# A transformer block on one core: constant column alone set, Wv and rope tables on other queues, biases in three loads, identity and mask copies later, order table re-laid

## Chip, core and metric

The kernel runs on one core of a Trainium2 chip. The metric is the device time of one execution in microseconds (us); the median of three runs stands for a kernel.

## What is computed

One block over 1024 rows of 256 elements, all in float32: layer norm, attention with 16 heads of width 16, rotary embedding and a causal mask, then a gated feed-forward part whose weights are rounded to an 8-bit float.

```python
x = x + attn(layernorm(x), Wq, bq, Wk, bk, Wv, bv, Wo, bo)
#   xq, xk, xv = x @ W.T + b;  xq, xk = rope(xq), rope(xk)
#   softmax(xq xk / 4, causal) @ xv @ Wo.T + bo
x = x + ffn(layernorm(x), gate_w, up_w, down_w, gate_scale, up_scale, down_scale)
#   silu((x @ f8(gate_w)) * gate_scale) * ((x @ f8(up_w)) * up_scale) -> (. @ f8(down_w)) * down_scale
```

## The kernel before

The rows are eight tiles of 128 (t = 0 to 7), in two chunks of four. The program is a list of named steps with a number. `plan_steps` describes each step (its engine, an assumed length, what it comes after, how many PSUM banks it takes), and `Plan.solve` lays them out in one order per engine. Two tables of numbers steer that order: `PATIENCE` says how long an engine may let a ready step wait for a more urgent one, `FAVOUR` adds to the urgency of each kind of step in eight sections of its numbers. `build` then writes each engine's program in that order, with a semaphore wait ahead of each step. So a number in a table changes only the order of steps (and the banks that they use), never their count.

The steps of the first part, for each tile: `stats`, `mean`, `eps` (VectorE, L941 to L949), `power` (GpSimd, L750) and `xn` (VectorE, L954) are the layer norm; `turn_xn` (TensorE, L1163) transposes it, `xn_copy` (ScalarE, L863) and `xn_low` (VectorE, L962) take its high and low halves out of PSUM; `qk` (L1171), `qk_low` (L1176, and L1180 for the bias) and `v` (L1186, L1188) are the projections; `qk_copy` (ScalarE, L853) and `v_copy` (L857) take them out. `rope` (GpSimd, L767 and L771) and `rope_cos` (VectorE, L979) multiply with the tables, `rope_sum` (VectorE, L989) adds, `high` (L870) and `low` (L776) or `low_dve` (L993) split, `turn_stack` (TensorE, L1197) transposes into the stacks, and `stack_act` (L874) or `stack_dve` (L996) copies them.

The weights are turned as well: `turn_w` 0 to 3 (TensorE, L1156) for Wq, Wk, Wv and Wo, `w_copy` (ScalarE, L840), `w_low` (VectorE, L958). The first `qk` needs `w_low 1`, the first `v` needs `w_low 2`. `bias_high` (ScalarE, two casts at L845) and `bias_low` (VectorE, L971) prepare the biases for the product at L1180. On TensorE some matmuls on zeros stand between the first steps (`WARM_UP`, L1144).

Attention goes in eight units (two chunks by four groups of four heads) and twice over the scores. First `set_mask` (L1210) and `max` (L1226) on TensorE give scores, of which `taken` (VectorE, L1028) takes the row maxima, in 6 or 14 pieces a unit; `neg`, `shift` (L1234), `shift_copy` (L889) and the load `shift_in` put them below the stack. Then `score` (L1246), `exp` (ScalarE, L883), `mask` (GpSimd, L799), `pv` (L1263), `o_copy`, `turn_o` (L1269) and `norm` (L1050). The matrix `v_ones` holds v with a column of ones behind each head, whose product is the sum of the exponentials. Behind it come `turn_attn`, `project` (L1285), the second layer norm, and the feed-forward part: `gate` and `up` (L1303), `tanh`, `gated`, `fuse`, `fh`, `fl`, `down` (L1314), `scaled`, `out`, `store`. Between them GpSimd and VectorE round the weights in 14 pieces (`raw`, `exponent`, `magic`, `round`, `check`, `rounded`).

Loads are issued by SyncE (L683 to L707) and ScalarE (L818 to L823, and the rope tables at L658), each in the order in which they stand. SyncE begins with x of tile 0, Wq, x of tile 1, x of tiles 2 and 3, x of tiles 4 to 7, the mask in three pieces, the second half of the two rope tables, Wo. ScalarE begins with the identity, Wk, the biases in six pieces of one row, Wv, the first half of the rope tables.

## Time and profile before

| | us |
|---|---|
| median of three runs | 227.06 |
| lowest and highest | 226.72, 227.51 |
| the profiled execution | 227.67 |
| its span in the profile | 225.9 |
| TensorE busy | 206.1 (91%) |
| VectorE busy | 178.8 (79%) |
| ScalarE busy | 142.7 (63%) |
| GpSimd busy | 122.7 (54%) |

The profile is of one execution. Its span is the stretch from the first to the last instruction; the profiled execution's own time is 1.8 us longer. In the rows PE is TensorE's matmuls, PEld its weight loads, DVE VectorE, ACT ScalarE, POOL GpSimd; a q behind a name (SPq, ACTq) is the engine's sequencer, which issues loads. L12 is line 12 of the kernel. A granted clock of 1.00 is 2.4 GHz, 0.50 is 1.2 GHz. Ends of matmuls are modelled, so a busy TensorE need not be one at its peak.

### The profile page before, as it was taken

How to read it: one execution, taken by the hardware profiler on the slowest of the kernel's cores; microseconds unless marked ns; L12 is line 12 of the kernel's file. 1: busy time of each engine (PE TensorE's matmuls, PEld its weight loads, DVE VectorE, ACT ScalarE, POOL GpSimd, SP SyncE). 2: the span in 40 equal slices, each digit the busy share in tenths (PEclk: the TensorE clock that was granted, in tenths of full speed). 3: DMA queues.
4: the chain of work that ended last, by engine and by line, in shares of the span. 5: the costliest groups of instructions: out<-in, count | busy, mean ns of one | idle time of the engine just before them, and what ended most of it. 6: DMA issues, size and time to landing. Idle time of an engine off the chain costs nothing.

```text
span 225.9 us, 4561 instructions
## 1 busy us (share of the span) xinstructions
PE 206.1 (91%) x1584; PEld 128.3 (57%) x1584; DVE 178.8 (79%) x311; ACT 142.7 (63%) x233; POOL 122.7 (54%) x147
## 2 busy tenths in 40 slices
PE   7799999999889988999889999899999999999970
PEld 2488778767535534544334444453353589888960
DVE  6869994799996999999998998899364189846711
ACT  2746779654544686676775678688899653554420
POOL 3159978901112479787185106646758335266654
PEclk9999999999967999999999999999999999999995
DMA  5910000000200000111101100011020000001002
GB/s 191 270 16 4 0 1 3 0 0 5 73 0 4 3 3 1 39 38 36 39 0 38 38 0 6 5 44 42 8 51 1 0 3 0 0 0 61 34 0 93
DMA packets 9825, 6.51 MB, mean 29 GB/s; under 512 B 4231, under 2 KB 9741, under 8 KB 9805
## 3 DMA queue, kind: packets, MB, share of 16 engines
q1 hardware_dynamic: 8048, 5.58, 8.9%
q10 hardware_dynamic: 1756, 0.66, 1.1%
q8 instruction: 13, 0.21, 0.4%
q14 instruction: 8, 0.06, 0.1%
HBM read 5.06 MB, written 1.05 MB: 27 GB/s over the span
## 4 chain that ended last, share of the span: by engine, by line
PE 47%; DVE 29%; POOL 8%; issue 7%; DMA 3%; ACT 3%; ACTq 1%; POOLq 1%; DVEq 0%
DVE maxes L1028 21%; PE ps L1263 10%; PE ps L1303 10%; PE ps L1246 7%; POOL qk_sin L771 5%; PE ps L1226 4%; PE ps L1314 3%; PE ps L1285 3%; DMA w_in<-in_L_attn_Wv_dram 3%; PE ps L1171 2%; PE ps L1197 2%; PE ps L1234 2%; DVE w_work L1003 1%; DVE w_work L1009 1%; ACT probs L883 1%
## 5 line engine op out<-in xcount | busy, mean ns | idle before, releaser
L883 ACT ACTIVATE probs<-ps 128x1024 f32<-128x1024 f32 (+3 forms) x96 | 74.4, 814 | 26.2 <-PE ps L1246 22.6
L1028 DVE TENSOR_REDUCE maxes<-ps 128x2 f32<-128x1024 f32 (+2 forms) x80 | 85.4, 1111 | 5.5 <-PE ps L1226 5.1
L1263 PE MATMUL ps<-probs,v_ones 128*32 128x512 f32 (+3 forms) x384 | 42.0, 514 | 0.1
L1246 PE MATMUL ps<-q_stack,k_stack 50*128 50x512 f32 (+3 forms) x192 | 38.3, 403 | 4.0 <-DVE maxes L1028 2.6
L1226 PE MATMUL ps<-k_stack,q_stack 48*128 48x512 f32 (+3 forms) x192 | 37.8, 411 | 1.6 <-DVE maxes L1028 0.7
L799 POOL TENSOR_SCALAR_AFFINE_SELECT probs<-probs 128x512 f32<-128x512 f32 x32 | 20.5, 642 | 30.6 <-ACT probs L883 30.3
L1246 PEld LDWEIGHTS ps<-q_stack,k_stack 50*128 50x128 f32 x192 | 19.0, 185 | 27.5 <-ACT probs L883 15.4
L1226 PEld LDWEIGHTS ps<-k_stack,q_stack 48*128 48x128 f32 x192 | 18.5, 190 | 12.1 <-ACT probs L883 4.5
L807 POOL TENSOR_TENSOR fl<-fuse,fh 128x512 fp32r<-128x512 f32 x12 | 15.4, 1287 | 14.4 <-ACT fh L920 14.4
L1197 PE MATMUL ps<-ident_sb,parts 128*128 128x128 f32 x128 | 19.5, 278 | 0.1
L771 POOL TENSOR_TENSOR qk_sin<-w_work,sin_sb 128x256 f32<-128x256 f32 x16 | 17.5, 1121 | 3.6 <-ACT w_work L853 3.6
L782 POOL TENSOR_TENSOR w_work<-w_work 128x384 f32<-128x384 f32 (+1 forms) x14 | 12.5, 891 | 9.8 <-DVE w_work L1009 9.8
L1210 PE MATMUL ps<-mask_bf,ident_bf 64*128 64x128 bf16 (+1 forms) x192 | 15.8, 240 | 2.1 <-DVE maxes L1028 1.8
L1197 PEld LDWEIGHTS ps<-ident_sb,parts 128*128 128x128 f32 x128 | 14.6, 141 | 3.5 <-issue 1.1
L1263 PEld LDWEIGHTS ps<-probs,v_ones 128*32 128x32 f32 x384 | 7.9, 109 | 11.5 <-issue 7.2
L914 ACT ACTIVATE tanh_sb<-ps,half_gate 128x512 f32<-128x512 f32 x12 | 8.3, 691 | 9.2 <-PE ps L1303 8.7
L1210 PEld LDWEIGHTS ps<-mask_bf,ident_bf 64*128 64x128 bf16 x192 | 6.2, 94 | 13.4 <-DVE maxes L1028 6.2
L784 POOL TENSOR_TENSOR w_work<-w_work 128x384 f32<-128x384 f32 (+1 forms) x14 | 12.6, 901 | 1.1
L1314 PE MATMUL ps<-w_down,fh 128*128 128x256 f32 x48 | 12.2, 288 | 1.0 <-POOL fl L807 1.0
L920 ACT CAST fh<-fuse 128x512 fp32r<-128x512 f32 x12 | 7.5, 624 | 7.6 <-PE ps L1314 5.5
L874 ACT CAST k_stack<-ps 128x512 fp32r<-128x512 f32 x16 | 9.3, 586 | 4.5 <-PE ps L1197 4.3
L1314 PE MATMUL ps<-w_down,fl 128*128 128x256 f32 x48 | 11.9, 281 | 0.0
(109 smaller groups left out, 377.9 us busy)
## 6 DMA issues: line engine op xcount, KB each, us to landing
out_dram<-out_sb SPq DMA_DIRECT2D x4, 256.0 KB, 2.1
w_work<-in_L_ffn_gate_w_dram SPq DMA_DIRECT2D x4, 192.0 KB, 2.3
w_work<-in_L_ffn_up_w_dram SPq DMA_DIRECT2D x4, 192.0 KB, 2.3
w_work<-in_L_ffn_down_w_dram SPq DMA_DIRECT2D x6, 128.0 KB, 2.0
x_sb<-in_L_attn_x_dram SPq DMA_DIRECT2D x1, 512.0 KB, 5.8
x_sb<-in_L_attn_x_dram SPq DMA_DIRECT2D x2, 128.0 KB, 3.3
w_in<-in_L_attn_Wk_dram ACTq DMA_DIRECT2D x1, 256.0 KB, 4.2
w_in<-in_L_attn_Wq_dram SPq DMA_DIRECT2D x1, 256.0 KB, 3.9
```

What stands on the lines that cost most here:

```text
L771: last = nc.gpsimd.tensor_tensor(o[:, :, :, a], v[:, :, :, 1 - a], s[:, :, a].unsqueeze(1).to_broadcast([P, 2 * H, D // 2]), ALU.mult)
L799: nc.gpsimd.affine_select(out=block_, in_=block_, compare_op=ALU.is_ge, fill=0.0, base=0, pattern=[[0, G], [1, P]], channel_multiplier=-1) ...
L807: nc.gpsimd.tensor_tensor(fl[:, n % 2, :], fuse[:, n % 2, :], fh[:, n % 2, :].bitcast(fp32), ALU.subtract).then_inc(fl_ready, 1)
L883: nc.scalar.activation(probs[:, k % PROBS, 2 * pair:2 * pair + 2, q0:C], ps[:, b0:b1 + 1:b1 - b0, q0:C], ACT.Exp, scale=SCALE).then_inc(ex ...
L1028: nc.vector.reduce_max(maxes[:, u % 2, k0 // C, col:col + 2 * ni].rearrange("p (i b) -> p b i", b=2), ps[:, bank:bank + 2, 0:ni * w].rearr ...
L1197: last = nc.tensor.transpose(ps[:, bank[0], h * P:(h + 1) * P], parts[:, t % 2, b // 2, 2 * i:2 * i + 2, :].rearrange("p h r -> p (h r)"). ...
L1210: nc.tensor.matmul(ps[:, o, 0:ni * w].rearrange("p (i w) -> p i w", i=ni)[:, :, w - P:w], ident_bf[mine, s, :], mask_bf[mine, s, :].unsque ...
L1226: last = nc.tensor.matmul(ps[:, bank[a], i * w:(i + 1) * w], half(q_stack, g, h, STACK)[:, t * P:(t + 1) * P], half(k_stack, g, h, STACK)[ ...
L1246: last = nc.tensor.matmul(ps[:, bank[i], q0:C], half(k_stack, g, h, ROWS)[:, j * P:(j + 1) * P], half(q_stack, g, h, ROWS)[:, c * C + q0:( ...
L1263: last = nc.tensor.matmul(ps[32 * h:32 * h + 32, o, q0:C], v_ones[:, j, (g * G + h) * (D + 1):(g * G + h) * (D + 1) + 32], probs[:, k % PR ...
L1303: last = nc.tensor.matmul(ps[:, bank[0], :], w[:, k, it * P:(it + 1) * P], xs[:, k, :], start=(k == 0 and a == 0), stop=(k == EK - 1 and a ...
L1314: last = nc.tensor.matmul(ps[:, o[i // 2], (i % 2) * E:(i % 2 + 1) * E], fs[:, n % 2, i * P:(i + 1) * P], w_down[:, it, :], start=(it == 0 ...
```

## The change

- `v_ones` is no longer filled with ones from end to end (2296 columns); the columns of ones alone are set, and the 15 columns behind the last head.
- Wv is loaded by SyncE, ahead of x of tiles 4 to 7, in place of by ScalarE. The first half of the rope tables is loaded by SyncE too, behind the mask.
- The six bias loads of one row each become three of two rows each.
- The casts that make the bf16 identity, on ScalarE, are now a part of the step `mask_copy`.
- Of sixteen matmuls on zeros none is added; they stand in other places (`WARM_UP`).
- The assumed arrivals, the assumed lengths of `bias_high` and `mask_copy`, and both tables have other numbers. Of the tables one line of each stands here, as the numbers tell a reader nothing; all lines of `FAVOUR` differ.

```diff
--- before.py
+++ after.py
@@ -24,87 +24,88 @@
 PATIENCE = {
-    'gpsimd': 1500, 'scalar': 200, 'stay': 500, 'sync': 400, 'tensor': 100, 'vector': 100,
+    'gpsimd': 400, 'scalar': 50, 'stay': 0, 'sync': 100, 'tensor': 100, 'vector': 100,
 }
...
-    'power': (0, 150, 0, 0, 0, 0, 1000, 6000),
...
+    'power': (-40000, 80000, 300, 5000, 5000, 5000, 5000, -20000),
...
@@ -115,7 +116,7 @@
 COS_BY_DVE = [0, 2, 3, 6]
 LOW_BY_DVE = [0, 1, 2, 3]
 
-WARM_UP = {("turn_w", 0): 8, ("turn_w", 1): 1, ("turn_xn", 1): 5, ("qk", 0): 2}
+WARM_UP = {("turn_w", 0): 8, ("turn_w", 1): 2, ("turn_w", 2): 4, ("qk", 0): 2}
 
 
 MAX_AHEAD = 3
@@ -301,8 +302,8 @@
 
     all_stacks = [by_stack(n) for n in range(4 * T)]
 
-    arrivals = {"x_in": [3250, 5400, 6500, 6500, 9500, 9500, 9500, 9500], "w_in": [4950, 5500, 7600, 13000],
-                "bias_in": [6000], "rope_in": [9800, 12500], "bo_in": [14500], "mask_in": [11000]}
+    arrivals = {"x_in": [3250, 5700, 7000, 7000, 9900, 9900, 9900, 9900], "w_in": [5200, 6000, 8100, 13500],
+                "bias_in": [5000], "rope_in": [10500, 13000], "bo_in": [15000], "mask_in": [11000]}
     for kind, times in arrivals.items():
         for n, (before, ns) in enumerate(zip([0] + times, times)):
             p.add((kind, n), f"dma_{kind}{n}", float(ns - before))
@@ -310,7 +311,7 @@
         p.add(("turn_w", i), "tensor", 437.0, [("w_in", i)], banks=1)
         p.add(("w_copy", i), "scalar", 483.0, [("turn_w", i)])
         p.add(("w_low", i), "vector", 599.0, [("w_copy", i)], frees=("turn_w", i))
-    p.add(("bias_high", 0), "scalar", 1400.0, [("bias_in", 0)])
+    p.add(("bias_high", 0), "scalar", 1660.0, [("bias_in", 0)])
     p.add(("bias_low", 0), "vector", 860.0, [("bias_high", 0)])
     for t in range(T):
         p.add(("stats", t), "vector", 333.0, [("x_in", t), at("mean", t - 2)])
@@ -347,7 +348,7 @@
         p.add(("bo", t), "gpsimd", 690.0, [("turn_stack", 4 * T - 1), ("bo_in", 0)])
     N = len(weight_pieces)
     p.add(("rounding_begins", 0), "clock", ROUND_AT)
-    p.add(("mask_copy", 0), "scalar", 300.0, [("mask_in", 0)])
+    p.add(("mask_copy", 0), "scalar", 1000.0, [("mask_in", 0)])
     for n in range(N):
         wide = weight_pieces[n][0] < 2
         p.add(("raw", n), "sync", 420.0, [at("rounded", n - 2), ("rounding_begins", 0), ("rope", T - 1), ("rope_cos", COS_BY_DVE[-1]),
@@ -691,14 +692,16 @@
             load_w(0)
             load_x(1)
             load_x(2)
+            load_w(2)
             load_x(3)
 
             sp.dma_start(causal_sb[:, 0, :], causal[:, C - P:C]).then_inc(mask_in, 16)
             for b in range(2):
                 sp.dma_start(causal_sb[HALF * b:HALF * (b + 1), 1, :],
                              causal[HALF * (1 - b):HALF * (2 - b), C - P:C]).then_inc(mask_in, 16)
-            for table, sb_table in ((cos_t, cos_sb), (sin_t, sin_sb)):
-                load_rope(sp, table, sb_table, 1)
+            for c in range(NC):
+                for table, sb_table in ((cos_t, cos_sb), (sin_t, sin_sb)):
+                    load_rope(sp, table, sb_table, c)
             load_w(3)
             sp.dma_start(bo_bc[:, :], bo.rearrange("(a n) -> a n", a=1).to_broadcast([P, E])).then_inc(bo_in, 16)
             sp.dma_start(down_bc[:, :], down_scale.rearrange("(a n) -> a n", a=1).to_broadcast([P, E])).then_inc(scale_in, 16)
@@ -818,28 +821,25 @@
             act.dma_start(ident_sb[:, :], ident).then_inc(ident_in, 16)
             act.dma_start(w_in[:, 1, :, :], Wk.rearrange("(b p) e -> p b e", p=P)).then_inc(qkv_w_in[1], 16)
             for i, b in enumerate((bq, bk, bv)):
-                for r in BIAS_ROWS:
-                    act.dma_start(bias_raw[r:r + 1, i * E:(i + 1) * E], b.rearrange("(a n) -> a n", a=1)).then_inc(bias_in, 16)
-            act.dma_start(w_in[:, 2, :, :], Wv.rearrange("(b p) e -> p b e", p=P)).then_inc(qkv_w_in[2], 16)
+                act.dma_start(bias_raw[BIAS_ROWS[0]:BIAS_ROWS[1] + 1:BIAS_ROWS[1] - BIAS_ROWS[0], i * E:(i + 1) * E],
+                              b.rearrange("(a n) -> a n", a=1).to_broadcast([2, E])).then_inc(bias_in, 16)
             act.wait_ge(warm_set, 1)
             nc.scalar.activation(exp_of_zero[:, :], warm[0:1, 0:1], ACT.Exp)
-            for table, sb_table in ((cos_t, cos_sb), (sin_t, sin_sb)):
-                load_rope(act, table, sb_table, 0)
-            act.wait_ge(ident_in, 16)
-            nc.scalar.copy(ident_bf[:, 0, :], ident_sb[:, :])
-            for b in range(2):
-                last = nc.scalar.copy(ident_bf[:, 1, HALF * b:HALF * (b + 1)], ident_sb[:, HALF * (1 - b):HALF * (2 - b)])
-            last.then_inc(ident_ready, 1)
             for step in order["scalar"]:
                 kind, n = step[:2]
                 if kind == "mask_copy":
+                    act.wait_ge(ident_in, 16)
+                    nc.scalar.copy(ident_bf[:, 0, :], ident_sb[:, :])
+                    for b in range(2):
+                        last = nc.scalar.copy(ident_bf[:, 1, HALF * b:HALF * (b + 1)], ident_sb[:, HALF * (1 - b):HALF * (2 - b)])
+                    last.then_inc(ident_ready, 1)
                     act.wait_ge(mask_in, 48)
                     nc.scalar.copy(mask_bf[:, :, :], causal_sb).then_inc(mask_set, 1)
                 elif kind == "w_copy":
                     act.wait_ge(w_turned, n + 1)
                     nc.scalar.copy(weights_of(n, 0), turned_weights(n)).then_inc(w_copied, 1)
                 elif kind == "bias_high":
-                    act.wait_ge(bias_in, 96)
+                    act.wait_ge(bias_in, 48)
                     act.wait_ge(ones_set, 1)
                     for r, dst in zip(BIAS_ROWS, (bias_rows, bias_cut)):
                         last = nc.scalar.copy(dst[r:r + 1, :], bias_raw[r:r + 1, :])
@@ -931,7 +931,8 @@
 
             nc.vector.memset(ones[:, :].bitcast(fp32), 1.0)
             nc.vector.memset(bias_rows[:, :].bitcast(fp32), 0.0).then_inc(ones_set, 1)
-            nc.vector.memset(v_ones[:, :, :], 1.0).then_inc(v_pads_set, 1)
+            nc.vector.memset(v_ones[:, :, 0:H * (D + 1)].rearrange("p t (h r) -> p t h r", r=D + 1)[:, :, :, D:D + 1], 1.0)
+            nc.vector.memset(v_ones[:, :, H * (D + 1):], 1.0).then_inc(v_pads_set, 1)
             for step in order["vector"]:
                 kind, n = step[:2]
                 if kind == "stats":
```

On ScalarE the rows at the start of its work, before the change (from the first activation on; the two loads are of the rope tables):

```order
8 L825 ACTIVATE exp_of_zero<-probs 1x1
9 L658 DMA cos_sb<-in_cos_dram 128x4x16
10 L658 DMA sin_sb<-in_sin_dram 128x4x16
11 L829 CAST ident_bf<-ident_sb 128x128
12 L831 CAST ident_bf<-ident_sb 128x64 x2
13 L840 CAST w_t<-ps 128x2x256 x2
14 L863 CAST xn_t<-ps 128x256
15 L845 CAST bias_rows<-probs 1x768
16 L845 CAST probs<-probs 1x768
17 L863 CAST xn_t<-ps 128x256
18 L840 CAST w_t<-ps 128x2x256
19 L837 CAST mask_bf<-probs 128x256
```

And the same place after the change:

```order
7 L827 ACTIVATE exp_of_zero<-probs 1x1
8 L845 CAST bias_rows<-probs 1x768
9 L845 CAST probs<-probs 1x768
10 L863 CAST xn_t<-ps 128x256
11 L840 CAST w_t<-ps 128x2x256 x3
12 L863 CAST xn_t<-ps 128x256
13 L832 CAST ident_bf<-ident_sb 128x128
14 L834 CAST ident_bf<-ident_sb 128x64 x2
15 L837 CAST mask_bf<-probs 128x256
16 L853 COPY w_work<-ps 128x512
```

The two bias casts (`bias_high`) are first now, ahead of every weight copy; the identity's casts have moved from before the weight copies to before the mask's.

On TensorE the rows from `turn_w 1` to the first projections, before (`ps<-ident_sb,w_in` turns a weight, `ps<-probs` are matmuls on zeros, `ps<-ident_sb,w_work` turns a tile of x):

```order
5 L1156 MATMUL ps<-ident_sb,w_in 128x128 x4
6 L1144 MATMUL ps<-probs 128x512 x5
7 L1163 MATMUL ps<-ident_sb,w_work 128x128 x2
8 L1156 MATMUL ps<-ident_sb,w_in 128x128 x4
9 L1144 MATMUL ps<-probs 128x512 x2
10 L1171 MATMUL ps<-w_t,xn_t 128x512 x8
11 L1176 MATMUL ps<-w_t,xn_t 128x512 x2
12 L1180 MATMUL ps<-bias_rows,ones 128x512
```

And after:

```order
5 L1157 MATMUL ps<-ident_sb,w_in 128x128 x4
6 L1145 MATMUL ps<-probs 128x512 x4
7 L1157 MATMUL ps<-ident_sb,w_in 128x128 x4
8 L1164 MATMUL ps<-ident_sb,w_work 128x128 x2
9 L1145 MATMUL ps<-probs 128x512 x2
10 L1172 MATMUL ps<-w_t,xn_t 128x512 x4
11 L1177 MATMUL ps<-w_t,xn_t 128x512 x2
12 L1181 MATMUL ps<-bias_rows,ones 128x512
```

`turn_w 2` (Wv) stands before `turn_xn 1` now, and `qk_low 0` with its bias product follows on `qk 0` alone, where it followed on `qk 0` and `qk 1`.

On VectorE the rows around the first row maxima (`maxes<-ps`), before:

```order
60 L989 TENSOR_TENSOR qk_rot<-qk_cos,qk_sin 128x512
61 L979 TENSOR_TENSOR qk_cos<-w_work,cos_sb 128x512
62 L989 TENSOR_TENSOR qk_rot<-qk_cos,qk_sin 128x512
63 L1028 TENSOR_REDUCE maxes<-ps 128x2x2 x2
64 L1028 TENSOR_REDUCE maxes<-ps 128x2 x4
65 L1028 TENSOR_REDUCE maxes<-ps 128x2x2 x2
```

And after:

```order
61 L980 TENSOR_TENSOR qk_cos<-w_work,cos_sb 128x512
62 L990 TENSOR_TENSOR qk_rot<-qk_cos,qk_sin 128x512
63 L963 TENSOR_TENSOR xn_t<-ps,xn_t 128x256
64 L1029 TENSOR_REDUCE maxes<-ps 128x2x2 x2
65 L1029 TENSOR_REDUCE maxes<-ps 128x2
66 L990 TENSOR_TENSOR qk_rot<-qk_cos,qk_sin 128x512
67 L1029 TENSOR_REDUCE maxes<-ps 128x2 x3
68 L990 TENSOR_TENSOR qk_rot<-qk_cos,qk_sin 128x512
```

Before, seven of the eight `rope_sum` (L989) stand ahead of the first maximum; after, six do (L990), and the seventh and eighth stand three and six maxima in.

## Rows read from the trace of the kernel before

**Rows 1.** Windows: length, PE, PEld, DVE, ACT, POOL busy us, granted clock, DMA.
```profile
0.00:10.90 10.90, 7.66 (x33) 3.86 (x33) 7.98 (x18) 5.39 (x12) 2.82 (x11) 1.00 0.88 227
10.90:42.70 31.80, 30.78 (x212) 26.41 (x212) 24.77 (x51) 23.31 (x49) 26.38 (x26) 1.00 0.05 9
42.70:64.00 21.30, 19.20 (x202) 12.95 (x200) 21.23 (x28) 11.90 (x20) 4.71 (x5) 1.00 0.06 21
64.00:71.00 7.00, 6.77 (x35) 2.55 (x36) 6.12 (x9) 1.84 (x4) 1.90 (x2) 0.51 0.01 2
71.00:120.00 49.00, 45.13 (x397) 22.80 (x399) 45.78 (x64) 35.61 (x53) 31.50 (x40) 1.00 0.06 19
120.00:178.90 58.90, 56.84 (x483) 25.39 (x475) 45.03 (x88) 46.06 (x66) 32.64 (x45) 1.00 0.08 22
178.90:225.90 47.00, 39.69 (x236) 34.35 (x236) 27.88 (x59) 18.54 (x33) 22.80 (x20) 0.95 0.07 23
```

**Rows 2.** Chain of waits, first 15 us: start, length, what.
```profile
3.83 6.21 DMA w_in<-in_L_attn_Wv_dram
10.18 0.63 PE ps L1156 x4
...
13.78 0.60 ACT w_work L853
...
14.51 2.11 POOL qk_sin L771 x2
```

**Rows 3.** Timeline of TensorE, the first `qk` matmuls.
```profile
10.89 2.18 PE L1171 MATMUL ps<-w_t,xn_t 128*128 128x512 f32 x8
```

**Rows 4.** Timeline of VectorE: start, busy us, line, tile [idle before, releaser].
```profile
0.90 0.17 DVE L932 MEMSET ones<- 128x128 f32 x1 [0.90 <-PEq L1344]
...
2.30 1.97 DVE L934 MEMSET v_ones<- 128x2296 f32 x1 [0.43 <-issue]
4.19 0.37 DVE L941 BATCH_NORM_STATS2 stats<-x_sb 128x6 f32<-128x256 f32 x1
...
8.59 0.68 DVE L958 TENSOR_TENSOR w_t<-ps,w_t 128x512 fp32r<-128x512 f32 x1
...
9.80 0.95 DVE L971 TENSOR_TENSOR bias_rows<-probs 1x768 fp32r<-1x768 f32 x1 [0.20 <-ACT probs L845]
...
41.08 1.66 DVE L989 TENSOR_TENSOR qk_rot<-qk_cos,qk_sin 128x512 f32<-128x512 f32 x1 [2.93 <-POOL parts L776]
42.66 2.67 DVE L1028 TENSOR_REDUCE maxes<-ps 128x4 f32<-128x512 f32 x3
```

**Rows 5.** Timeline of GpSimd, its two gaps between ropes.
```profile
33.11 1.28 POOL L767 TENSOR_TENSOR qk_cos<-w_work,cos_sb 128x512 f32<-128x512 f32 x1 [1.14 <-ACT w_work L853]
...
37.50 2.21 POOL L771 TENSOR_TENSOR qk_sin<-w_work,sin_sb 128x256 f32<-128x256 f32 x2 [1.02 <-ACT w_work L853]
```

**Rows 6.** DMA issues: KB each, median us from issue to landing.
```profile
w_in<-in_L_attn_Wk_dram ACTq DMA_DIRECT2D x1, 256.0 KB, 4.2
...
ident_sb<-in_ident_dram ACTq DMA_DIRECT2D x1, 64.0 KB, 2.7
...
sin_sb<-in_sin_dram SPq DMA_DIRECT2D x1, 32.0 KB, 5.7
```

**Rows 7.** Timeline of ScalarE and of SyncE's queue at the start.
```profile
1.71 1.49 SPq L683 DMA_DIRECT2D x_sb<-in_L_attn_x_dram  x3
...
5.67 0.28 ACT L829 CAST ident_bf<-ident_sb 128x128 bf16<-128x128 f32 x1
5.86 0.39 ACT L831 CAST ident_bf<-ident_sb 128x64 bf16<-128x64 f32 x2
...
8.10 0.83 ACT L845 CAST bias_rows<-probs 1x768 fp32r<-1x768 f32 x1
...
11.46 0.41 ACT L837 CAST mask_bf<-probs 128x256 bf16<-128x256 f32 x1
```

**Rows 8.** Waits of VectorE: who for whom, us in total, times, longest.
```profile
DVE maxes L1028 <- PE ps L1226: 5.1, 10, 2.3
```

142 lines of the change are left out of this document (71 added, 71 removed), and 14 rows, old and new, of the table FAVOUR.

## Prediction, made before the result was known

> **What bounds the kernel now.** I read the windows by stage first [rows 1], since one busy share would mix stages with different limits. TensorE is the engine that is nearly always occupied: of the 31.8 us from 10.9 to 42.7 it is busy 30.78, and of the 58.9 us from 120 to 178.9 it is busy 56.84. The matmuls of the program are the same before and after, so the end can only come earlier by the time in which TensorE stands still or runs at its lower clock. That is, by stretch: 3.24 us up to 10.9; 1.02 us up to 42.7; 2.10 us up to 64; a stretch of 7 us with a granted clock of 0.51, that is 1.2 GHz instead of 2.4; 3.87 us from there to 120; 2.1 us to 178.9; 7.3 us in the last 47, most of them at the very end, where only the output is left. From 42.7 to 120 VectorE is busy too (21.23 of 21.30, then 45.78 of 49.00 us): it takes the row maxima, and the chain runs through them. So this part has two limits at once, and a lead counts there in so far as both engines have it.
>
> The chain of waits [rows 2] shows how the first 15 us go. Wv is issued at 3.83 us and lands 6.21 us later; its transposes come at 10.18, only then the first `qk` matmuls at 10.89 [rows 3], the first `qk_copy` at 13.78 and the first rope product at 14.51. VectorE's timeline [rows 4] shows that this is one wait and not several: the low halves of Wk are ready at 8.59 + 0.68 = 9.27, so without Wv standing ahead on TensorE the first `qk` could begin there. The same rows show the other gap: VectorE waits 2.93 us for GpSimd before 41.08, and takes the first maximum at 42.66. GpSimd itself has two gaps there, 1.14 and 1.02 us, both waiting for a `qk_copy` [rows 5].
>
> **The change part by part.**
>
> *The constant column.* The memset of 2296 columns takes 1.97 us and ends at 4.27; one of 128 columns takes 0.17 [rows 4]. The two that replace it write 128 and 120 columns, so 0.34 us: 1.6 us less on VectorE. The first statistics begin at 4.19, as it ends. What lands first is x: how early is not shown, the shortest flight in the rows is 2.7 us [rows 6], so 0.80 + 2.7 = 3.5. So `stats 0` and `xn 0` come up to 0.7 us earlier. That is hidden: Wq's transposes stand ahead of `turn_xn 0` on TensorE. I put 0 in the sum (0 to 0.7).
>
> *Biases.* Three issues in place of six, and nothing behind them on ScalarE's queue. The three end at about 2.9 us (0.3 to 0.6 us each); the six end at 3.81, where 3.83 follows. Flights in the rows go from 2.7 to 6.2 us [rows 2, 6], so the last bias lands between 5.3 and 8.8. It stands behind Wk, which lands at 1.23 + 4.2 = 5.4, and I take 5.7. Now `bias_high` is the first step of ScalarE, so everything there queues behind it: 5.7 + 2 x 0.83 = 7.4 [rows 7]. Then `xn_copy 0` to 7.7, `w_copy 0` and `w_copy 1`, about 0.5 us apart, to 8.7.
>
> *VectorE behind it.* `bias_low` (0.95) stands ahead of `w_low 0`: 7.4 to 8.3. Then `w_low 0` (0.68), `xn 1` (0.35) and `w_low 1` (0.68) end at about 10.0. This is the new last wait of `qk 0`: it begins at 10.1 in place of 10.89. Wv is out of it. It is issued fifth on SyncE's queue, at 0.80 + 4 x 0.5 = 2.8 [rows 7]; with the longest flight of the rows, 6.2, it lands at 9.0, and its transposes (0.63) end at 9.6, inside the wait.
>
> *Order on TensorE.* The first `qk_copy` had to wait for eight matmuls of `qk 0` and `qk 1`, two of `qk_low 0` and the bias product: 13.78 - 10.89 = 2.9 us. Now it waits for four, two and one, seven in place of eleven: 2.9 x 7/11 = 1.8, so it begins at 11.9 in place of 13.78, and the first rope product at 12.6 in place of 14.51: 1.9 us earlier.
>
> *Casts of the identity and the mask.* The identity's casts, 0.28 + 0.39 = 0.67 us, move from before `w_copy 0` to before the mask's copy (0.41), and both stand between `xn_copy 1` and `qk_copy 0` now [rows 7]. ScalarE has done `xn_copy 1` by about 10.1, so they end at 11.2, and 0.7 us of waiting for TensorE is left ahead of `qk_copy 0` at 11.9: cost 0. The cover goes if the mask lands after 11.5: its last issue is the ninth, at about 5.0, and the longest flight, 6.2, gives 11.2.
>
> *Rope tables.* Both halves now follow the mask on SyncE's queue. The first half's second table is the eleventh issue, 0.80 + 10 x 0.5 = 5.8, or 6.1 with the longer issues of small pieces; from there 5.7 [rows 6] or 6.2 us give 11.5 to 12.3. Needed at 12.6: cost 0, and the cover is 0.3 to 1.1 us.
>
> *A rule against this.* The rows show that a load's flight grows with all that is in flight: Wk, issued early, takes 4.2 us, Wv 6.21, and both queues are loading then [rows 2, 6]. The Trainium skill ("DMA: Bandwidth & Descriptors", section "Issuing engines are not separate DMA queues") says the same, that the queues share the engines and moving a load only saves issue time. By that rule Wv gains only its 1.0 us of issue time, and the tables, moved back, lose more than Wv gains. It is the third rival.
>
> *Order table, projection.* On GpSimd the two `power` steps of tiles 5 and 6 come ahead of `rope 3`, where they stood behind it. So `xn 5` and `xn 6` come some 2.6 us earlier and the gaps of 1.14 and 1.02 us [rows 5] should close. On VectorE three maxima now stand ahead of `rope_sum 6`, and on TensorE `set_mask 0 0` to `max 0 2` ahead of `qk 7`. The three take 2.67 us [rows 4], which is the length of the 2.93 us gap. So VectorE's lead at the first maxima is up to 1.9 + 2.67 = 4.6 us. TensorE cannot follow that far: it was busy in all but 1.02 us of that stretch. Its lead is 0.8 (start) plus most of the 1.02, 0.8.
>
> *Maxima.* With VectorE the further ahead of the two, TensorE waits less for banks. In 42.7 to 64 it idles 2.10 and then 3.87 us to 120 [rows 1]. I take 1.3 of these 6.0: the smaller part, since VectorE stays nearly full. Bounds are 0 and 3.0, what is left of VectorE's lead.
>
> *Second half.* `gate 0` and `tanh 0` move ahead of the last products of unit 7. TensorE idles only 2.1 us between 120 and 178.9 [rows 1], so I put 0 (1 us either way). The last steps are the same on every engine.
>
> **Sum.** 0.8 + 0.8 + 1.3 = 2.9 us. The profiled execution took 227.67 with a span of 225.9, 0.6 above the median of the runs, 227.06. Span after: 223.0; median after: 227.06 - 2.9 = 224.2.
>
> **Rivals.**
> 1. *The low clock goes too.* The 7 us at 0.51 come after a stretch in which TensorE was busy 19.20 of 21.30 us [rows 1] and waited for maxima. At full clock they hold 3.4 us less of TensorE, but VectorE is full on both sides, and idles for TensorE 5.1 us in all while it takes maxima [rows 8]. About 2.3 us come back: 221.9. For it: `pv 0 0` and `pv 0 1` now come some three maxima earlier in that thin stretch. Against: the stretch is thin because VectorE is the limit, and seven maxima still stand in a row without a transpose between them.
> 2. *A second stretch at low clock.* Another 7 us at 0.51, where `turn_stack` now comes late or where the maxima of the first tiles thin TensorE out, hold 3.4 us more of it. TensorE is then the engine that is behind, so the 1.3 us of shorter waits are gone as well: 224.2 + 3.4 + 1.3 = 228.9. From 225.5, with the 1.3 gone, it is slower by over 0.3% (227.8) once the new stretch is longer than 2.3 / 0.49 = 4.7 us. For it: the present one followed on a TensorE at 90%, and maxima now begin earlier, with fewer other steps left to fill between them. Against: the same number of steps of each kind is spread over the same time.
> 3. *The loads are not faster, only reordered.* Rope tables at 13 to 13.5 and the mask after them: 0.4 to 0.9 of the start goes, and GpSimd's lead with it; 2.9 - 1.2 leaves 225.3. The page of the Trainium skill named above stands for this one. Against it: the tables have a cover of 0.3 to 1.1 us.
> 4. *Late biases.* The three new loads are the first thing that ScalarE waits for. A landing at 8.8 instead of 5.7 moves `qk 0` to 13.2, 2.3 us later than before; of the forecast's terms 0.8 + 1.3 are still won, so 227.06 + 2.3 - 2.1 = 227.3; it is slower by over 0.3% from a landing at 9.3 on. Against it: they are small, and the queue ahead of them holds only the identity and Wk.
> 5. *The new table loses in the middle what it wins at the start*: from 65 to 178 us every engine's order differs, with the same number of steps. If TensorE idles half as much again as its 3.87 + 2.1 us, 3 us go: 227.2.
>
> **How the numbers follow.** Chances: forecast 0.36, rival 1 0.20, rival 2 0.12, rival 3 0.12, rival 4 0.08, rival 5 0.12. The time is that of the first. The range takes in rival 1 with the half microsecond that the constant column may still give (221.4) and reaches up to rivals 4 and 5 with a little of their spread, 227.6; it leaves out rival 2 (0.12) and the far ends of the others. The measurement tells a change of about 0.3%, 0.7 us, from none. Faster: the forecast and rivals 1 and 3, 0.68, and a part of rival 5, 0.04: 0.72. Within 0.3%: rival 4 and a third of rival 5, 0.12. Slower: rival 2 and the last third of rival 5, 0.16.
>
> **What would show it.** First `qk` matmul at 9.5 to 10.6 and the first rope product at 12 to 13; VectorE's wait of 2.93 us gone and its first maximum by 38 us (42.66 less 1.9 of start and less that wait, 37.8); no gap of over 0.5 us on GpSimd between two ropes. TensorE idle between 42.7 and 120 at 4.7 in place of 6.0 us. The granted clock in the middle decides between forecast and rivals 1 and 2; a first `bias_rows` cast after 7 us speaks for rival 4, a rope product that waits for a load for rival 3. I am wrong if the first maximum comes early and the end does not.

## The result, and the profile after

The changed kernel takes 234.97 us (median of four runs, 233.56 to 239.57), the kernel before 226.89 in the same session: ratio 1.0333 [1.0298, 1.0369], 7.5 us slower where 2.9 us faster was forecast. The profiled execution of the changed kernel is the one of 239.57 us, which the ratio leaves out: its rows are read for what happens where, and the price of each part from the ratios of the experiments. The mean granted clock of that execution is 0.911; in the other three it is 0.942 to 0.959, so its rows show the loss at its largest.

The windows of the changed kernel, at the places of [rows 1] (length, PE, PEld, DVE, ACT, POOL busy us, granted clock, DMA):

```profile
0.00:10.90 10.90, 6.61 (x28) 3.11 (x28) 3.46 (x12) 3.54 (x6) 2.82 (x11) 1.00 0.75 202
10.90:42.70 31.80, 28.92 (x182) 24.50 (x182) 27.14 (x54) 20.82 (x47) 22.37 (x23) 0.89 0.08 17
42.70:64.00 21.30, 18.25 (x182) 13.29 (x178) 18.82 (x27) 13.57 (x23) 7.59 (x8) 0.96 0.04 11
64.00:71.00 7.00, 7.00 (x69) 3.67 (x69) 5.48 (x8) 2.21 (x5) 0.42 (x2) 0.88 0.01 4
71.00:120.00 49.00, 47.37 (x329) 23.43 (x328) 39.36 (x53) 27.95 (x46) 28.62 (x36) 0.72 0.07 19
120.00:178.90 58.90, 55.92 (x477) 26.09 (x476) 52.35 (x93) 44.27 (x61) 33.73 (x44) 1.00 0.09 25
178.90:237.80 58.90, 51.71 (x335) 38.54 (x333) 30.83 (x69) 29.17 (x51) 25.85 (x25) 0.96 0.05 19
```

Two stretches have changed. Up to 42.7 us the clock is no longer 1.00, and from 71 to 120 it is 0.72 where it was 1.00: TensorE is busy 47.37 of 49.00 us there, but at half speed for more than half of the time. A busy share alone would read this as an improvement over the 45.13 of before.

The chain of waits shows the start (compare [rows 2]; start, length, what):

```profile
3.38 5.41 DMA probs<-in_L_attn_bv_dram
8.81 0.83 ACT bias_rows L845
9.65 0.84 ACT probs L845
10.52 0.95 DVE bias_rows L972
...
12.11 0.41 DVE w_work L955
...
14.17 1.71 PE ps L1172 x4
15.88 0.85 PE ps L1177 x2
16.73 0.44 PE ps L1181
17.19 0.59 ACT w_work L853
...
17.92 2.14 POOL qk_sin L774 x2
```

The last bias lands at 8.8 us, both casts and the bias's low half follow, and only then VectorE turns to the weights: the first rope product comes at 17.92 in place of 14.51. Wv, which the chain ran through before, is out of it. TensorE's timeline shows what the wait does to its clock:

```profile
8.13 0.66 PE L1157 MATMUL ps<-ident_sb,w_in 128*128 128x128 f32 x4 [0.59 <-DMA w_in<-in_L_attn_Wv_dram]
12.65 0.66 PE L1164 MATMUL ps<-ident_sb,w_work 128*128 128x128 f32 x2 [3.87 <-DVE w_work L955]
13.11 1.06 PE L1145 MATMUL ps<-probs 128*128 128x512 bf16 x2
13.61 2.27 PE L1172 MATMUL ps<-w_t,xn_t 128*128 128x512 f32 x4
```

It idles 3.87 us, and the four projections behind that take 2.27 us, where eight took 2.18 before [rows 3]: 1.2 GHz. And at the first maxima, VectorE's timeline, as [rows 4]:

```profile
42.74 0.41 DVE L963 TENSOR_TENSOR xn_t<-ps,xn_t 128x256 fp32r<-128x256 f32 x1
43.08 2.67 DVE L1029 TENSOR_REDUCE maxes<-ps 128x4 f32<-128x512 f32 x3
45.67 0.67 DVE L990 TENSOR_TENSOR qk_rot<-qk_cos,qk_sin 128x512 f32<-128x512 f32 x1
48.72 3.22 DVE L1029 TENSOR_REDUCE maxes<-ps 128x2 f32<-128x768 f32 x3 [2.37 <-PE ps L1227]
```

The wait of 2.93 us for GpSimd ahead of the first maximum is gone; a wait of 2.37 us for TensorE stands behind the third one in its place, and the first maximum comes at 43.08 us, later than before (42.66). Who waits for whom, in total (us, times, longest; [rows 8] has 5.1):

```profile
DVE maxes L1029 <- PE ps L1227: 12.6, 14, 2.4
DVE gated L1091 <- ACT tanh_sb L914: 11.2, 7, 4.8
```

### The profile page after: what moved, and what is told of

It is laid out like the page before. It is cut to its first block, busy times and chain, and to the rows that moved or that the text cites. A ratio compares the mean times of both kernels' runs of the same rounds, so it can differ in the third digit from the quotient of the medians.

```text
span 237.8 us, 4562 instructions
## 1 busy us (share of the span) xinstructions
PE 215.8 (91%) x1584; PEld 132.6 (56%) x1584; DVE 177.4 (75%) x312; ACT 141.5 (60%) x233; POOL 121.4 (51%) x147
## 4 chain that ended last, share of the span: by engine, by line
PE 57%; DVE 17%; issue 10%; ACT 6%; POOL 3%; DMA 3%; ACTq 1%; POOLq 1%; SPq 0%; DVEq 0%
PE ps L1264 14%; PE ps L1247 10%; PE ps L1304 9%; DVE maxes L1029 7%; PE ps L1227 5%; PE ps L1315 3%; ACT probs L883 3%; PE ps L1286 3%; DMA probs<-in_L_attn_bv_dram 2%; PE ps L1270 2%; PE ps L1211 2%; PE ps L1198 2%; DVE qk_rot L990 2%; PE ps L1172 1%; DVE qk_cos L980 1%
## 5 line engine op out<-in xcount | busy, mean ns | idle before, releaser
L1264 PE MATMUL ps<-probs,v_ones 128*32 128x512 f32 (+3 forms) x384 | 46.2, 559 | 0.5 <-ACT probs L883 0.2
L1247 PE MATMUL ps<-q_stack,k_stack 50*128 50x512 f32 (+3 forms) x192 | 42.3, 448 | 4.5 <-ACT probs L883 3.2
L1247 PEld LDWEIGHTS ps<-q_stack,k_stack 50*128 50x128 f32 x192 | 20.5, 204 | 36.7 <-ACT probs L883 19.2
L1227 PEld LDWEIGHTS ps<-k_stack,q_stack 48*128 48x128 f32 x192 | 19.6, 204 | 9.1 <-issue 3.9
L774 POOL TENSOR_TENSOR qk_sin<-w_work,sin_sb 128x256 f32<-128x256 f32 x16 | 16.8, 1071 | 3.1 <-ACT w_work L853 3.1
L1211 PE MATMUL ps<-mask_bf,ident_bf 64*128 64x128 bf16 (+1 forms) x192 | 16.7, 253 | 0.6 <-DVE xn_t L963 0.5
L1091 DVE SCALAR_TENSOR_TENSOR gated<-tanh_sb,ps 128x512 f32<-128x512 f32 x12 | 8.3, 688 | 11.3 <-ACT tanh_sb L914 11.2
L1101 DVE SCALAR_TENSOR_TENSOR fuse<-gated,half_gu,ps 128x512 f32<-128x512 f32 x12 | 8.9, 744 | 5.3 <-PE ps L1304 5.0
```

Of the source, the lines that this page charges most:

```text
L774: last = nc.gpsimd.tensor_tensor(o[:, :, :, a], v[:, :, :, 1 - a], s[:, :, a].unsqueeze(1).to_broadcast([P, 2 * H, D // 2]), ALU.mult)
L1211: nc.tensor.matmul(ps[:, o, 0:ni * w].rearrange("p (i w) -> p i w", i=ni)[:, :, w - P:w], ident_bf[mine, s, :], mask_bf[mine, s, :].unsque ...
L1227: last = nc.tensor.matmul(ps[:, bank[a], i * w:(i + 1) * w], half(q_stack, g, h, STACK)[:, t * P:(t + 1) * P], half(k_stack, g, h, STACK)[ ...
L1247: last = nc.tensor.matmul(ps[:, bank[i], q0:C], half(k_stack, g, h, ROWS)[:, j * P:(j + 1) * P], half(q_stack, g, h, ROWS)[:, c * C + q0:( ...
L1264: last = nc.tensor.matmul(ps[32 * h:32 * h + 32, o, q0:C], v_ones[:, j, (g * G + h) * (D + 1):(g * G + h) * (D + 1) + 32], probs[:, k % PR ...
```

## The experiments

Two theories stood at the outset. A: the biases, late and first on ScalarE, cost the 7 us. B: the new order does, by thinning TensorE out so that its clock falls. All ratios are to the kernel before, timed on the same chip in the same session; "old order" is that of the tables before, "new loads" are Wv and the rope tables on SyncE, the biases in three loads, the constant column and the identity's casts as changed.

**The two halves of the change.** One kernel has the old tables with everything else new, the other the new tables and `WARM_UP` with everything else old:

```diff
# e1: after.py with
-FAVOUR, PATIENCE, arrivals, lengths, WARM_UP of after
+FAVOUR, PATIENCE, arrivals, lengths, WARM_UP of before
# e2: before.py with
-FAVOUR, PATIENCE, arrivals, lengths, WARM_UP of before
+FAVOUR, PATIENCE, arrivals, lengths, WARM_UP of after
```

> All edits but the order: loads, memset and the place of the identity's casts as in the changed kernel; both tables, the assumed arrivals and the matmuls on zeros as before. Theory A (the biases land at 8.8 us and stand at the head of ScalarE, which delays the start by 3 us): in the old order two weight copies stand ahead of the biases, so only some 0.7 to 1 us of the landing shows; with Wv out of the way the first rope product comes at 13.5 to 14.5 and the time is 225 to 227. Theory B (the new order costs, the loads are harmless): the same, 225 to 227. If the loads themselves are the cost, whatever the order, it is 229 or more.

> The order alone: both tables, assumed arrivals and matmuls on zeros of the changed kernel, with the loads, the memset and the identity's casts of before. Theory A: the six loads of before are seen landing for the first time, since the bias casts are first on ScalarE here too; if they land at 6 to 7 us the start is 2 us better than in the changed kernel and the time about 229 to 231. Theory B: the low clock in the middle comes with the order, so 231 to 236, with stretches below 0.7 between 80 and 120 us as in the changed kernel.

e1: 225.73 us, 0.9926 [0.9892, 0.9959], a little faster. e2: 229.55 us, 1.0088 [1.0052, 1.0124], a little slower. Most of the loss needs the new order, and the order alone is not enough: 1.0088 is far from 1.0333. It takes the new order together with the new loads. Theory B had written 231 to 236 us for e2, with a low clock between 80 and 120 us; in its profile the clock is 1.00 from 65 to 120 us.

**Where the bias steps stand.** e3 issues the three bias loads ahead of Wk. e4 leaves the loads and moves the steps:

```diff
# e3: after.py with the load of Wk behind the loop over the biases
-            act.dma_start(w_in[:, 1, :, :], Wk.rearrange("(b p) e -> p b e", p=P)).then_inc(qkv_w_in[1], 16)
             for i, b in enumerate((bq, bk, bv)):
...
+            act.dma_start(w_in[:, 1, :, :], Wk.rearrange("(b p) e -> p b e", p=P)).then_inc(qkv_w_in[1], 16)
# e4: after.py and, behind plan_steps,
+    order["scalar"].remove(("bias_high", 0))
+    order["scalar"].insert(order["scalar"].index(("w_copy", 1)) + 1, ("bias_high", 0))
+    order["vector"].remove(("bias_low", 0))
+    order["vector"].insert(order["vector"].index(("xn_low", 0)) + 1, ("bias_low", 0))
```

> The changed kernel with its three bias loads issued ahead of Wk on ScalarE's queue; nothing else differs. Theory A: if they were late because they stand behind Wk, they land by 6 us, the first rope product comes at 14 to 15 instead of 17.9 and the time falls by 3 us or more, to 231 or less; if it is their form (two rows, a stepped partition), they still land after 8 us. Theory B: the start is better and the middle still falls to the low clock, 231 to 234.

> The changed kernel with only two steps moved: the bias casts behind the second weight copy on ScalarE, the bias subtraction behind the first low half of x on VectorE. The biases still land at 8.8. Theory A: the first qk begins near 9.5 and the first rope product at 13 to 13.5, and TensorE's idle 3.9 us at 8.8 to 12.7 are gone with the low clock at 10 to 19; the time falls to 227 to 230. Theory B: the start is as good, but the low clock between 85 and 120 stays, and the time with it at 230 to 233.

e3: 232.13, 1.0220 [1.0168, 1.0273]. The biases land at 6.67, but Wk at 10.38, and the rope product comes at 16.92: one late load was exchanged for another. e4: 227.74, 1.0049 [1.0006, 1.0091]; first rope product 13.27. Two steps moved, and 6.4 of the 7.5 us are gone (1.0333 less 1.0049, by 227). So A names the largest part. The ratio of e4 stands for seven of its ten runs; the other three took 230.6 to 231.5 us, two of them at a mean clock of 0.955, so a part of the 6.4 is a fall of the clock that these seven runs were spared.

**Is that price one of the order?** e7 does to the old order what the change did: e1 with `bias_high` first on ScalarE and `bias_low` ahead of `w_low 0`.

```diff
# e7: the kernel of e1 and, behind plan_steps,
+    order["scalar"].remove(("bias_high", 0))
+    order["scalar"].insert(0, ("bias_high", 0))
+    order["vector"].remove(("bias_low", 0))
+    order["vector"].insert(order["vector"].index(("w_low", 0)), ("bias_low", 0))
```

> The kernel with the old order and the new loads (225.73 us, first rope product at 13.06), with only the two bias casts put first on ScalarE and the bias's low half ahead of the weights' on VectorE, as the changed kernel has them. Theory A (the late biases at the head of ScalarE are the main cost, whatever the rest of the order): the biases land at 8.2 to 8.8 us, the first rope product comes at 17 to 18, and the time is 225.7 plus 4.4 for the pure delay up to 225.7 plus 7.2, the amount that the same placement cost in the new order: 230.1 to 233. Theory B (only the new order makes a late start so dear): at most the pure delay, 228 to 230.

229.34, 1.0104 [1.0037, 1.0172]: by the ratios 4.0 us more than e1. In the profiles the first rope product comes at 16.17 in place of 13.06, 3.1 us later, and the span is 227.4 in place of 224.3: 3.1 longer. In the old order a late start costs about its own length. In the new one the same two steps cost 6.4 by the ratios. There the starts lie further apart too: the first rope product comes at 17.92 and 13.27, 4.65 us, since TensorE's clock falls at the start as well. That the new order makes the steps dearer than the old one does, by 2.4 us, is only just outside what the four intervals allow (2.1 us, an estimate from their widths). TensorE's timeline of e7:

```profile
7.70 0.59 PE L1148 MATMUL ps<-probs 128*128 128x512 bf16 x2
11.60 0.44 PE L1167 MATMUL ps<-ident_sb,w_work 128*128 128x128 f32 x2 [3.30 <-DVE w_work L958]
```

It idles 3.30 us, and the clock behind it, from 10.9 to 42.7 us, is 1.00.

**The form of the loads.** e5 is the changed kernel with six bias loads of one row.

```diff
# e5: after.py with
-                act.dma_start(bias_raw[BIAS_ROWS[0]:BIAS_ROWS[1] + 1:BIAS_ROWS[1] - BIAS_ROWS[0], i * E:(i + 1) * E],
-                              b.rearrange("(a n) -> a n", a=1).to_broadcast([2, E])).then_inc(bias_in, 16)
+                for r in BIAS_ROWS:
+                    act.dma_start(bias_raw[r:r + 1, i * E:(i + 1) * E], b.rearrange("(a n) -> a n", a=1)).then_inc(bias_in, 16)
```

> The changed kernel, but with the bias loads as before (six loads of one row each in place of three of two rows). In the changed kernel's trace the last bias lands at 8.8 us, in the kernel with the new order but the old loads at 7.13 (there Wv also comes behind them on ScalarE's queue and not from SyncE). If the two-row form makes them late, they land by 7.5 here, bias_high begins 1.3 us earlier, rope 0 begins near 16.6 in place of 17.92, and the time falls by 1.3 to 2 us, from 235.0 to about 233. If it is Wv, which SyncE now issues ahead of them, the last bias lands at 8.5 or later, since the sixth issue ends 0.4 us later, and the time stays within 0.5 us of 235.0.

230.87, 1.0163 [1.0085, 1.0240]: 3.9 us less than the changed kernel. In its profile the biases land at 7.28, TensorE idles 2.15 us, the clock stays at 1.00 to 42.7 us and the first rope product comes at 14.35. That looks like a verdict on the form. But e16 (below) has the same six loads with the same issue times, and there they land at 8.77:

```profile
8.77 0.83 ACT L845 CAST bias_rows<-probs 1x768 fp32r<-1x768 f32 x1 [3.44 <-DMA probs<-in_L_attn_bv_dram]
12.61 0.66 PE L1164 MATMUL ps<-ident_sb,w_work 128*128 128x128 f32 x2 [4.75 <-DVE w_work L955]
```

The landing moves between executions, and one pair of profiles settles nothing. All profiles together do show a difference. With three loads behind Wk the landing can be read in eleven, from 7.85 to 8.81. With six it was over by 7.53 in four of five (7.13 in e2, 7.28 in e5; in e15 and e18 the casts begin at 7.53 and 7.25 without a wait for it), and the fifth is the 8.77. So the form with two rows usually lands later, by up to a microsecond, where I had expected it earlier. How much of the 3.9 us is the form, and how much the low clock of the changed kernel's four runs, is not shown.

**The clock at the start.** e6 and e10 add 14 matmuls on zeros to the changed kernel, e6 ahead of `qk 0`, e10 ahead of `turn_xn 1`.

```diff
-WARM_UP = {("turn_w", 0): 8, ("turn_w", 1): 2, ("turn_w", 2): 4, ("qk", 0): 2}
+WARM_UP = {("turn_w", 0): 8, ("turn_w", 1): 2, ("turn_w", 2): 4, ("qk", 0): 16}                      # e6
+WARM_UP = {("turn_w", 0): 8, ("turn_w", 1): 2, ("turn_w", 2): 4, ("turn_xn", 1): 14, ("qk", 0): 2}   # e10
```

> The changed kernel with 14 more matmuls on zeros ahead of the first projection, where TensorE stood idle for 3.87 us; at full clock they take about 3.1 us. Nothing in the output changes. If the late start costs more than its own length because TensorE falls to its low clock behind that wait (10 to 19 us), the first stretches show a clock near 1.00 now, the first rope product comes at about 16.5 in place of 17.92, and the time falls by 1.4 us or more, to 233.5 or less. If the low clock in the middle (85 to 120 us) hangs on the start as well, it falls by 4 us or more, to 231 or less. If the clock costs nothing there (the low halves of the weights set the start anyway), the time stays at 235.0.

> The changed kernel with 14 matmuls on zeros where TensorE really stands idle: ahead of the transposes of tile 1, behind those of Wv (in the run with them ahead of the first projection they stood behind that wait and only delayed it). Nothing in the output changes. Theory: the 3.87 us of idling let TensorE fall to its low clock (0.61 from 10 to 15 us, 0.71 from 15 to 20), and that is why the first rope product comes 3.6 us later than in the kernel with single-row bias loads whose biases land only 1.5 us earlier. Then the clock is 1.00 up to 42 us here, the first rope product comes at 15.5 to 16.5, and the time falls by 1.5 to 3.5 us, to 231.5 to 233.5. Rival: the clock is not what makes it late: first rope product at 17.5 or later and 234.5 to 235.5.

e6: 235.76, 1.0400 [1.0346, 1.0454]. I had put the zeros at the wrong place: TensorE waits ahead of `turn_xn 1`, which stands before `qk 0`, so they only pushed the projection back, to 17.16. e10: 232.92, from 230.01 to 236.51 (before in that session 227.95); in its profile the clock is 1.00 to 42.7 us and the first rope product comes at 15.32 in place of 17.92. The low clock at the start is worth 2.6 us of start, less what the biases landed earlier (8.24 for 8.81): about 2.0. In e6, e10, e14, e16 and e17, all with extra matmuls, the time is up to 3.9 us longer than the span, where in every other run it is 1.7 or 1.8; why is not shown, and their times look worse by it than their spans (e10: 228.0 to 233.5).

**The clock in the middle.** The kernels of e4 and e5 have the same order from the first exponential on, and both profiles have it at 53.6 us; e5's span is 4.2 us longer. Windows of 5 us, e4:

```profile
75.00:80.00 5.00, 4.42 (x45) 2.39 (x44) 4.79 (x6) 3.44 (x6) 4.13 (x7) 1.00 0.01 2
80.00:85.00 5.00, 4.54 (x42) 2.03 (x40) 4.93 (x7) 3.86 (x6) 4.35 (x7) 1.00 0.02 3
85.00:90.00 5.00, 4.13 (x40) 2.17 (x32) 4.96 (x7) 2.43 (x3) 4.35 (x6) 1.00 0.00 0
90.00:95.00 5.00, 4.37 (x38) 2.09 (x38) 4.84 (x10) 3.54 (x6) 4.15 (x6) 1.00 0.15 41
```

and e5:

```profile
75.00:80.00 5.00, 4.42 (x45) 2.27 (x43) 4.79 (x6) 3.17 (x6) 4.45 (x7) 1.00 0.02 5
80.00:85.00 5.00, 4.63 (x30) 1.88 (x30) 4.93 (x7) 3.12 (x5) 4.35 (x7) 0.67 0.00 0
85.00:90.00 5.00, 5.00 (x26) 2.21 (x24) 3.33 (x4) 1.24 (x4) 2.98 (x5) 0.50 0.00 0
90.00:95.00 5.00, 5.00 (x37) 2.48 (x36) 3.77 (x8) 3.69 (x5) 3.27 (x4) 0.50 0.14 39
```

From 65 to 80 us TensorE and VectorE are busy alike to 0.01 us a window; then one keeps its clock and the other loses it for nearly 20 us. From 80 to 100 e5's clock is 0.57, so 8.6 us of full clock are missing, and 4.2 us of span are what they cost. Such a stretch stands in the changed kernel's profile too, and a second one from 110 to 120. Over all runs of the experiments (mean clock of each): of the kernel before and the variants with the old order, none of 146 is at 0.965 or below; of the 56 with the new order, the changed kernel's four among them, 28 are. A low clock at the start lowers that mean as well. But of the 18 with the bias steps late (e4, e9, e12), whose profiles show 1.00 up to 42.7 us, 7 are at 0.965 or below, and of the four of e7, late in the old order, none is: the fall needs the new order and no late start. The Trainium skill says in "TensorE: Matmul & The Clock Gate", section "What's actually happening", that activity is what releases the throttle, and that the moment of a transition varies between runs of one kernel. With the first agrees e10, where work in place of a wait leaves the clock at 1.00 at the start; the second the rows go beyond, as the fall comes in some runs of one kernel and not in others (e4: mean clocks from 0.987 down to 0.955).

Then two attempts to hold it: two extra matmuls of 256 columns ahead of each of six scores between 74 and 81 us, on e5 (e16) and on e10 (e17).

```diff
+                    if (v == 0 and m >= 6) or (v == 1 and m < 4):
+                        for i in (0, 1):
+                            nc.tensor.matmul(ps[:, bank[i], 0:2 * P], ident_bf[:, 0, :],
+                                             ident_bf[:, :, :].rearrange("p a b -> p (a b)"), start=True, stop=True)
```

> The changed kernel with six single-row bias loads (230.87 us; four runs: 231.50 at a mean clock of 0.945, 230.76 at 0.962, 230.97 at 0.964, 228.28 at 0.980), with two extra matmuls of 256 columns on TensorE ahead of each of six scores (the last two of unit 0 and the first four of unit 1, 74 to 81 us), 0.22 us each time; what they write is overwritten by the score. Its profiled run fell to the low clock at 81.9 us for 16 us, in the midst of the same instructions that a kernel of the same order passed at full clock. Theory: the new order stands so close to the thin stretch that lets the clock fall that it falls in some runs, and that costs those runs 2.5 to 4 us. Then most runs here show a clock of 0.97 or more and the median is 228 to 229.3. Rival: the low clock and the longer time are both signs of something else: 230.5 or more, with the same spread of clocks.

> The changed kernel with its idle wait filled by 14 matmuls on zeros (four runs: 230.01 at a mean clock of 0.980, 231.0 at 0.971, 236.5 at 0.939, 234.8 at 0.946), and with the same extra matmuls ahead of the same six scores. Theory: both stretches of low clock are what lies between a late start alone and the changed kernel's time; with both held, the runs lie at 229.5 to 231.5, and before plus the later first rope product (15.3 in place of 14.5) plus 2 us for the new order gives 230. Rival: the spread stays, and with it a median above 232.5.

e16: 231.69, six runs from 228.45 to 236.59 with clocks from 0.982 down to 0.949 in the same order as the times. e17: 233.62, 1.0272 [1.0236, 1.0308]. Neither held the clock: in both profiles it is 1.00 from 75 to 95 us and falls behind that. So the fall in the middle is shown to come with the new order; in the pair of e4 and e5 it costs about half a microsecond for each one missing. That a thin TensorE causes it stays a reading of the rows: the six places stood ahead of the fall that e5's profile has, in e16 and e17 it came later, and no run took it away.

**Where the order itself loses 2.8 us** (e4 to e1, 1.0049 to 0.9926). I suspected the early maxima: they are paid back by the wait of 2.37 us, since `qk 7` and the last stacks still have to go through TensorE. e9 puts `qk 7`, `qk_low 7` and `rope_sum 6` back ahead of them on e4, e12 moves `qk_copy 7` on ScalarE as well.

```diff
# e9: the kernel of e4 and
+    for step in (("qk_low", 7), ("qk", 7)):
+        order["tensor"].remove(step)
+        order["tensor"].insert(order["tensor"].index(("turn_stack", 11)) + 1, step)
+    order["vector"].remove(("rope_sum", 6))
+    order["vector"].insert(order["vector"].index(("taken", 0, 0)), ("rope_sum", 6))
# e12: e9 and
+    order["scalar"].remove(("qk_copy", 7))
+    order["scalar"].insert(order["scalar"].index(("stack_act", 12)), ("qk_copy", 7))
```

> The kernel with the new order and the bias steps late (227.74 us), with three steps put back where the kernel before has them: the last projection of q and k (qk 7, qk_low 7) ahead of the first maxima on TensorE, and rope_sum 6 ahead of the first maximum on VectorE. Theory: the new order pays for its early first maximum (38.83 us there, 41.26 with the old order) with VectorE's wait of 2.37 us behind the third one, since qk 7, the last v and the stacks still have to go through TensorE, and GpSimd waits 2.22 us for qk_copy 7. Then here the first maximum comes later, at about 40.5, that wait falls under 1 us, GpSimd's wait under 1 us, and the time falls towards that of the old order with the same loads, 225.7: 226.0 to 226.8. Rival: the new order loses its 2 us further back, between 80 and 178 us, where every engine's order differs too: then 227.5 to 228.

> As the kernel with qk 7 and rope_sum 6 put back (its undisturbed run took 228.41), and on ScalarE qk_copy 7 ahead of the copies of the stacks 12 and 13 too, as the kernel before has it: there it stood behind them, and so GpSimd still waited 3.33 us for it and VectorE 2.08 us for TensorE. Theory: the new order's early maxima are paid by that wait. Then GpSimd's wait falls to 1 us or less, VectorE's wait behind the third maximum to 1 us or less, and the time lies at 226 to 227. Rival: the 2 us between the two orders are lost further back: GpSimd's wait goes and the time stays at 227.5 to 228.5.

e9: 233.09, from 228.41 to 234.43 (before 227.95); the copy stood behind two stacks on ScalarE, GpSimd still waited 3.33 us. e12: 233.29, 1.0255 [1.0186, 1.0324]. Its VectorE:

```profile
40.71 1.65 DVE L1001 TENSOR_TENSOR qk_rot<-qk_cos,qk_sin 128x512 f32<-128x512 f32 x1 [1.98 <-POOL parts L790]
42.28 2.67 DVE L1040 TENSOR_REDUCE maxes<-ps 128x4 f32<-128x512 f32 x3
47.05 3.22 DVE L1040 TENSOR_REDUCE maxes<-ps 128x2 f32<-128x768 f32 x3 [2.09 <-PE ps L1238]
```

GpSimd's wait is gone and VectorE's 2.09 us stay, behind a later first maximum. The theory falls in this form: both kernels came out slower than e4, and with three and one of their four runs at a mean clock below 0.95 they say little of the order itself. What of the order costs the 2.8 us is not settled, but the profiles of e4 and e1 say where it is not. Up to the first exponential e4 is ahead, by 3.4 us (53.59 and 56.96). From there to the end of the span it takes 171.9 us and e1 167.3, though e1 has more of the low clock. The early maxima are a gain that reaches the first exponential; 4.6 us are lost behind it.

**What the gain of e1 is.** e13 is the kernel before with Wv alone moved; e15 is e1 with six bias loads.

```diff
# e13: before.py with
+            load_w(2)                          # on SyncE, behind load_x(2)
-            act.dma_start(w_in[:, 2, :, :], Wv.rearrange("(b p) e -> p b e", p=P)).then_inc(qkv_w_in[2], 16)
```

> The kernel before with one edit: Wv loaded by SyncE ahead of x of tiles 4 to 7, as in the changed kernel. If Wv is what gave the old order with the new loads its 1.4 us, its transposes come at 8.3 to 8.7 in place of 10.18, the first rope product at 13.0 to 13.3, and the ratio to before is 0.993 to 0.995. If the constant column and the biases have a part in it, the ratio lies at 0.996 to 1.000.

> The kernel with the old order and the new loads (225.73 us), but the biases in six loads of one row. The last bias lands at 7.1 to 7.3 us in place of 8.2, but in this order ScalarE turns to the biases at 8.06 only. If the two-row form costs only where the biases are waited for, bias_high begins 0.16 us earlier and the time stays at 225.7, within 0.3. If one load with two rows costs more than that elsewhere, or the six issues hold back Wk's flight, it differs by over 0.7.

e13: 225.72, 0.9955 [0.9924, 0.9985]; `qk 0` at 9.41 in place of 10.89, rope at 12.96. e15: 225.55, 0.9939 [0.9915, 0.9963]. In e13's profile Wv brings the whole of the earlier start (rope at 13.06 in e1), and by the ratios 1.0 of e1's 1.7 us, with intervals that overlap; the expectation had 0.993 to 0.995 for Wv alone and 0.996 or more if other edits had a part, and the measurement lies between. In the old order the form of the loads brings nothing that shows in the time.

**A faster version.** e8 moves `qk_low 0` directly behind `qk 0` on e1. e11 and e14 put four extra matmuls of 256 columns ahead of 16 and of 3 scores on e1; e18 has e15, e8 and e14 at once.

```diff
# e8: the kernel of e1 and
+    order["tensor"].remove(("qk_low", 0))
+    order["tensor"].insert(order["tensor"].index(("qk", 0)) + 1, ("qk_low", 0))
# e11: if v < 2: for i in (0, 1, 0, 1): the matmul shown for e16
# e14: if v == 0 and m < 3: for i in (0, 1, 0, 1): the same
```

> The kernel with the old order and the new loads (225.73 us), with one step moved on TensorE: the low half and the bias product of tile 0 directly behind the first projection of tile 0, seven matmuls ahead of the first copy in place of eleven. The bias product has to wait for the bias's low half, which ends at 10.88 us, so the first copy comes at 11.5 to 11.7 in place of 12.32 and the first rope product at 12.2 to 12.4 in place of 13.06: 0.7 us earlier. If the lead of the ropes reaches the end (they set the start of the row maxima), 225.0; if TensorE, which has lost nothing, sets it, 225.7 stays.

> The kernel with the old order and the new loads (225.73 us), with four more matmuls of 256 columns on TensorE ahead of each score of the first two units; what they write is overwritten by that score. In that kernel TensorE is busy 4.03 of the 5 us from 55 to 60 and then shows a clock of 0.60 and 0.71 in the next ten, 3.4 us of it lost in all; six or seven scores stand there. Theory: more work for TensorE in the thin stretch keeps its clock, at 0.43 us each they fit in the waits for VectorE (0.56, 0.26, 0.38), and the low-clock stretch from 61 to 68 us goes: 223 to 224.5. Rival: they delay the maxima, on which VectorE depends, by more than the clock gives, or the clock falls all the same: 226 to 228.

> The kernel with the old order and the new loads (225.73 us), with the four extra matmuls only ahead of the first three scores of unit 0, 1.3 us of TensorE in all; with them ahead of all 16 scores of two units the clock stayed at 1.00 and the time was 231.7. If these three places, the ones ahead of the fall of the clock at 61.0, are enough to hold it, 3.4 us of clock come back for 1.3 us of work: 223.5 to 225. If the clock falls all the same, only later, 226 to 227.

> The kernel with the old order and the new loads, with three things together that each stood at 225.6 to 225.8 alone: six single-row bias loads, qk_low 0 directly behind qk 0, and four extra matmuls ahead of the first three scores. If the earlier start (first rope product at 11.9 to 12.3 in place of 12.4 to 13.1) and the held clock from 61 to 68 us add up, 224.3 to 225.2; if each is hidden by the other limit (the row maxima on VectorE), 225.4 to 225.9 as alone.

e8: 225.81, 0.9968 [0.9939, 0.9998]: the rope comes 0.64 us earlier and nothing of it arrives, not even at the first maximum (41.34 and 41.26). e11: 231.69, 1.0162 [1.0105, 1.0219], with a mean clock of 0.992: the clock is held, and the maxima are late (VectorE waits 8.3 us for them in place of 5.4). e14: 225.80, 0.9958 [0.9924, 0.9992]. Two windows of e1:

```profile
60.00:65.00 5.00, 4.56 (x32) 2.67 (x32) 4.97 (x7) 2.22 (x3) 1.16 (x2) 0.60 0.00 0
65.00:70.00 5.00, 5.00 (x38) 2.24 (x30) 3.75 (x6) 2.17 (x5) 1.28 (x1) 0.71 0.01 3
```

And the same of e14:

```profile
60.00:65.00 5.00, 3.78 (x42) 2.26 (x38) 4.73 (x5) 2.65 (x4) 1.16 (x2) 1.00 0.01 3
65.00:70.00 5.00, 4.55 (x42) 2.35 (x41) 4.62 (x9) 3.17 (x6) 1.40 (x2) 1.00 0.00 0
```

Twelve small matmuls keep the clock through the stretch in which it falls in every profile of the old order without them, and the time does not move. Two things cancel. The first exponential of e1 and its first `gated`:

```profile
56.96 1.02 ACT L882 ACTIVATE probs<-ps 128x1024 f32<-128x1024 f32 x1 [0.65 <-PE ps L1246]
179.50 0.68 DVE L1090 SCALAR_TENSOR_TENSOR gated<-tanh_sb,ps 128x512 f32<-128x512 f32 x1
```

And of e14:

```profile
57.76 1.02 ACT L882 ACTIVATE probs<-ps 128x1024 f32<-128x1024 f32 x1 [1.41 <-PE ps L1250]
179.04 0.68 DVE L1090 SCALAR_TENSOR_TENSOR gated<-tanh_sb,ps 128x512 f32<-128x512 f32 x1
```

The extra matmuls delay the first exponential by 0.8 us, and the stretch behind it is 1.3 us shorter: 121.3 in place of 122.5. It is 121.3 in e18 too, and 122.2 to 122.8 in the six profiles of the old order without them. So the 3.4 us of clock are worth a little over 1 us, and most of that is paid for at the scores.

e18: 225.00, 0.9907 [0.9881, 0.9933], with the first rope product at 11.36, 2.1 us less than before. It has the lowest time of all, but its interval overlaps those of e1 and e15; that the three edits together give what none gave alone is not shown.

## Why the prediction was wrong, by its steps

- *The constant column.* Right. The first statistics begin at 3.27 in place of 4.19, a little more than the 0.7, and are hidden.
- *Biases.* **The step that failed most.** I took a landing at 5.7; it was 8.8, the upper bound. The queue too was slower (the first two-row issue takes 1.07 us, the third ends at 3.86 and not 2.9), but the flight is what missed, 5.41 us for 2 KB. I had called them small; in the rows [rows 6] 32 KB took 5.7, longer than 256 KB of Wk in 4.2, so the rows gave no ground to take a small load for an early one.
- *VectorE behind it.* Its chain of four operations was right to 0.1 us in length (2.6 us), and began 3.1 us late. Wv landed at 8.13, before the 9.0 I gave it.
- *Order on TensorE.* Right where the clock is whole: in e5 `qk 0` begins at 11.72 and `qk_copy 0` at 13.62, 1.9 us for the forecast's 1.8. In the changed kernel it is 3.6, at half clock.
- *Identity and mask casts, rope tables.* Right, cost 0: `qk_copy 0` waits for TensorE, and the tables' flights are 3.9 to 4.0 us in place of 5.7. The late start gave the casts more room than forecast.
- *The rule against it (rival 3).* The rival did not come. Wv gains 1.14 us in issue and 0.8 in flight (6.21 to 5.44), and landed 1.9 us earlier; e13 turns that into 0.9955. The gain in flight is no accident of one execution: the flight is 4.1 to 5.4 us in all eighteen kernels with Wv on SyncE, and 6.2 and 5.6 in the two with it on ScalarE, the kernel before and e2. That queues share the engines is what "DMA: Bandwidth & Descriptors" of the Trainium skill says ("Issuing engines are not separate DMA queues"), and it would have allowed the 1.14 alone; the measured flights go beyond it.
- *Order table, projection.* Half right. The wait of 2.93 us went and came back as 2.37. GpSimd's gaps did not close: 1.46 and 0.66 for 1.14 and 1.02, and in e4 a third of 2.22 stands ahead of the last rope. With the start repaired (e4) the first maximum comes at 38.83, near the 37.8 of the forecast: VectorE's lead was there, and nothing of it reached the end.
- *Maxima.* Wrong, and the second step that failed. I forecast that TensorE idles 1.3 us less, 4.7 in place of 6.0 from 42.7 to 64 and 71 to 120. In e4, whose clock is below 1.00 there only around 60 to 65 us, it idles 2.8 and 4.5 us there, 7.3 in all, and VectorE waits 6.0 us for TensorE in place of the 5.4 of e1. The changed kernel's own profile has 3.05 and 1.63, which add up to the very 4.7; that is no hit, as matmuls at a clock of 0.72 fill their own gaps.
- *Second half.* The 0 does not show in the rows: VectorE now waits 11.2 us for `tanh` in place of 2.5. In e4 the first `gated` comes 2.7 us earlier than in e1, the last 1.1 us later. How much of that is only `gate 0` standing earlier is not shown.
- *Rivals.* Rival 4 named the cause and its place (landing 8.8, `qk 0` at 13.2; measured 13.61) and gave 227.3. Its price was 2.3 less 2.1 of gains; it left out that the wait takes TensorE's clock and that the gains behind it were not there. Rival 5, a new table that loses in the middle what it wins at the start (227.2, chance 0.12), is what e4 shows once the biases are out of the way: 3.4 us ahead at the first exponential, and 1.0049 at the end. Rival 2, the second stretch at low clock, came with it, two rivals at once that I had weighed as exclusive. Rival 1 put 2.3 us on the low clock at 64 to 71 us; e14 against e1 shows 1.3 us for the like stretch, and 0.8 of delay ahead of it.

By the ratios: the loads gain 1.7 us (e1), the order costs 2.8 (e1 to e4), the late biases in that order 6.4 (e4 to the changed kernel): 7.5. Against the forecast of 2.9 us faster, e4 is 1.1 us slower: so the order's terms miss by 4.0 us even with the biases out of the way, and the biases by the 6.4. Of the 12.3 us between the spans of the two profiles, the changed kernel's and e4's, 4.3 are there at the first exponential (57.88 and 53.59); at the first `gated` it is 12.3. What is added between them lies where the clock is 0.72, in the slowest of the changed kernel's runs.

## What to carry to other kernels

A step that waits for a load must not be the first in an engine's order when other work there is ready, however small the load: price its landing at the longest flight the trace shows, and then price the wait on the other engines, whose clock may go with it. Where a clock falls or a load lands early in some runs only, count over all of them: one pair of profiles would have convicted the form of the loads and another acquitted it, and only the count over all profiles and runs says what comes with the form and what with the order. Where work is added to hold a clock, read apart what it delays ahead of the stretch and what the stretch gives back (0.8 and 1.3 us in e14); a time that does not move can hide both.

## What the runs showed of the hardware that I had not expected

- The landing of the last bias load, 1 KB or 2 KB and issued at 3.2 to 3.4 us, varied from 7.13 to 8.81 us between kernels and executions; three loads of two rows came later than six of one row in most (7.85 to 8.81 in eleven profiles, by 7.53 in four of five). "DMA: Bandwidth & Descriptors" (section "Rules for kernel authors") of the Trainium skill advises to join small transfers; here three in place of six brought no earlier landing.
- A single wait at the start moved the clock or did not: from 10.9 to 20 us it is 1.00 in e7, whose TensorE idled 3.30 us ahead of that, 0.81 in e6 (3.68 us) and 0.62 in the changed kernel and e16 (3.87 and 4.75 us).
- Missing clock costs less than itself in time: 4.2 of 8.6 us in e5 against e4, and 1.3 of 3.4 us in e1 against e14, each in a stretch where VectorE is nearly full once the clock is whole (4.8 to 5.0 of 5 us in e4, 4.6 to 4.7 in e14).
